# Attention's products with V: full precision in column tiles of 32, four units at a time

### What does this kernel compute?

```python
scores = jnp.einsum('bqhgd,bkhd->bhgqk', q, k) * scale
attn = jax.nn.softmax(scores, axis=-1)
out = jnp.einsum('bhgqk,bkhd->bqhgd', attn, v)
...
x = x + tanh(g_xattn) * (out @ Wo)
x = x + tanh(g_ffn) * ffn(layernorm(x))      # W_gate, W_up, W_down, hidden width 2752
```

### What does the change do?

V stays in full precision (`vc`) and is neither split nor spread out by GpSimd. P is copied from PSUM once, by VectorE, into `pt` in full precision, which has room for four pairs. The products with V run in full precision with 32 columns of V each, at the column tile of their head, and the four products of a pair write four different ranges of partitions. They are issued for four units at once, at every fourth step. The output is copied and split for four units at a time. The diff, cut to its core:

```diff
-        pt_h = at("pt_h", [P, 2, 4, 2 * P], F32R, o_x1)
-        pt_l = at("pt_l", [P, 2, 4, 2 * P], F32R, o_x1 + 8192)
+        pt = at("pt", [P, 4, 4, 2 * P], F32, o_x1)
...
-        vc_h = at("vc_h", [P, NB, 2 * P], F32R, o_vc)
-        vc_l = at("vc_l", [P, NB, 2 * P], F32R, o_vc + 4096)
+        vc = at("vc", [P, NB, 2 * P], F32, o_vc)
...
-            def build_vp(m):
-                a, b = m // NB // 2, m % NB
-                for vp, vc in ((vp_h, vc_h), (vp_l, vc_l)):
-                    dst = bass.AP(vp, (m % 2) * 4 * P, [[8 * P, P], [P + HD, 4], [1, HD]])
-                    ins = nc.gpsimd.tensor_copy(dst, vc[:, b, a * P:(a + 1) * P].rearrange("p (j d) -> p j d", j=4).bitcast(F32))
-                ins.then_inc(vp_built, 1)
...
-                copy(vc_h[:, b, :], ps[:, b % 2, 2 * P:4 * P]).then_inc(v_hi, 1)
+                copy(vc[:, b, :], ps[:, b % 2, 2 * P:4 * P]).then_inc(v_ready, 1)
...
-            def pt_out(g, n):
-                m, gi = n // 2, n % 2
-                act.wait_ge(pt_done, g * UNITS + (n + 1))
-                if m >= 2:
-                    act.wait_ge(pv_done, g * PAIRS + (m - 1))
-                copy(pt_h[:, m % 2, :, gi * P:(gi + 1) * P],
-                     ps[:, 3 + n % 2, :].rearrange("p (j q) -> p j q", j=4)).then_inc(pt_hi, 1)
...
-            def o_out(g, m):
-                k, b = m // NB, m % NB
-                act.wait_ge(pv_done, g * PAIRS + (m + 1))
-                copy(qo_h[:, 2 * k:2 * k + 2, b * P:(b + 1) * P],
-                     ps[:, 5, 0:2 * P].rearrange("p (g q) -> p g q", g=2)).then_inc(o_hi, 1)
+            def o_out(g, r):
+                k, b = r // 2, r % 2 * 2
+                act.wait_ge(pv_done, g * FOURS + (r + 1))
+                copy(qo_h[:, 2 * k:2 * k + 2, b * P:(b + 2) * P].rearrange("p g (b q) -> p b g q", b=2),
+                     ps[:, 5, :].rearrange("p (b g q) -> p b g q", b=2, g=2)).then_inc(o_hi, 1)
...
-            def v_out(G, b):
-                dve.wait_ge(v_hi, G * NB + (b + 1))
-                minus(vc_l[:, b, :], ps[:, b % 2, 2 * P:4 * P], vc_h[:, b, :]).then_inc(v_lo, 1)
...
             def pt_out(g, n):
                 m, gi = n // 2, n % 2
-                dve.wait_ge(pt_hi, g * UNITS + (n + 1))
-                where = (slice(None), m % 2, slice(None), slice(gi * P, (gi + 1) * P))
-                minus(pt_l[where], ps[:, 3 + n % 2, :].rearrange("p (j q) -> p j q", j=4), pt_h[where]).then_inc(pt_lo, 1)
+                dve.wait_ge(pt_done, g * UNITS + (n + 1))
+                if n >= 8:
+                    dve.wait_ge(pv_done, g * FOURS + (n // 4 - 1))
+                nc.vector.tensor_copy(pt[:, m % 4, :, gi * P:(gi + 1) * P],
+                     ps[:, 3 + n % 2, :].rearrange("p (j q) -> p j q", j=4)).then_inc(pt_ready, 1)
...
-            def weigh_values(g, m):
-                pe.wait_ge(pt_lo, g * UNITS + (2 * m + 2))
-                pe.wait_ge(vp_built, g * PAIRS + (m + 1))
-                if m >= 1:
-                    pe.wait_ge(o_lo, g * PAIRS + m)
-                for j in range(4):
-                    ins = three(ps[:, 5, 0:2 * P], vp_h[:, m % 2, j, :], vp_l[:, m % 2, j, :],
-                                pt_h[:, m % 2, j, :], pt_l[:, m % 2, j, :], j == 0, j == 3)
+            def weigh_values(g, r):
+                pe.wait_ge(pt_ready, g * UNITS + (4 * r + 4))
+                if r >= 1:
+                    pe.wait_ge(o_lo, g * FOURS + r)
+                for m in (2 * r, 2 * r + 1):
+                    k, b = m // NB, m % NB
+                    for j in range(4):
+                        head = slice(HD * j, HD * j + HD)
+                        ins = pe.matmul(ps[head, 5, m % 2 * 2 * P:(m % 2 + 1) * 2 * P],
+                                        vc[:, b, k // 2 * P + HD * j:k // 2 * P + HD * j + HD],
+                                        pt[:, m % 4, j, :], start=True, stop=True, tile_position=(0, HD * j))
                 ins.then_inc(pv_done, 1)
...
-                    if n >= 6 and n % 2 == 0:
-                        weigh_values(g, (n - 6) // 2)
+                    if n >= 8 and n % 4 == 0:
+                        weigh_values(g, (n - 8) // 4)
```

More of the change, by code:

```diff
@@ L31 @@
 UNITS = NB * NH * GQ
-PAIRS = UNITS // 2
+FOURS = UNITS // 4
 H2 = P // 2
@@ L141, in gated_cross_attention_ffn @@
         ct_raw = at("ct_raw", [P, 2, K8 * P], F32, o_vp)
-        vp_h = at("vp_h", [P, 2, 4, P], F32R, o_vp)
-        vp_l = at("vp_l", [P, 2, 4, P], F32R, o_vp + 4096)
         end = [o_small]
@@ L240, in gated_cross_attention_ffn @@
         q_hi, q_lo = sem("q_hi"), sem("q_lo")
-        pt_hi, pt_lo = sem("pt_hi"), sem("pt_lo")
+        pt_ready = sem("pt_ready")
         o_hi, o_lo = sem("o_hi"), sem("o_lo")
-        v_hi, v_lo = sem("v_hi"), sem("v_lo")
+        v_ready = sem("v_ready")
         k_hi, k_lo = sem("k_hi"), sem("k_lo")
@@ L259, in gated_cross_attention_ffn @@
         kb_zero = sem("kb_zero")
-        vp_zero = sem("vp_zero")
         kb_first = sem("kb_first")
         kb_in = [sem(f"kb_in{c}") for c in range(2)]
-        vp_built = sem("vp_built")
         maxed = sem("maxed")
@@ L448, in body @@
                     load_wc(g, 11)
-                sp.wait_ge(pv_done, g * PAIRS + PAIRS)
+                sp.wait_ge(pv_done, g * FOURS + FOURS)
                 if not last:
@@ L717, in body @@
                 nc.gpsimd.memset(kb_l[:, :, :].bitcast(F32), 0.0).then_inc(kb_zero, 1)
[L718 to L725, removed]
                 for n in range(UNITS):
@@ L731, in body @@
                     nc.gpsimd.tensor_tensor(p, p, r, ALU.mult).then_inc(normed, 1)
[L732 to L736, removed]
                 if not last:
@@ L789, in weight_sums @@
                 else:
-                    pool.wait_ge(pv_done, NG * PAIRS)
+                    pool.wait_ge(pv_done, NG * FOURS)
                 a11, a12 = fraw[par][:, 0, 0:HALF], fraw[par][:, 0, HALF:D]
@@ L963, in body @@
                 for n in range(STEPS + 1):
[L964 to L967, removed]
+                    if n >= 9 and n % 4 == 1:
+                        o_out(g, (n - 9) // 4)
                     if n < UNITS:
@@ L1261, in pt_out, with o_out @@
                 m, gi = n // 2, n % 2
-                dve.wait_ge(pt_hi, g * UNITS + (n + 1))
-                where = (slice(None), m % 2, slice(None), slice(gi * P, (gi + 1) * P))
-                minus(pt_l[where], ps[:, 3 + n % 2, :].rearrange("p (j q) -> p j q", j=4), pt_h[where]).then_inc(pt_lo, 1)
[L1266 to L1270, removed]
+                dve.wait_ge(pt_done, g * UNITS + (n + 1))
[3 more added lines that the diff above has]
+                     ps[:, 3 + n % 2, :].rearrange("p (j q) -> p j q", j=4)).then_inc(pt_ready, 1)
+            def o_out(g, r):
+                k, b = r // 2, r % 2 * 2
+                dve.wait_ge(o_hi, g * FOURS + (r + 1))
+                hi, lo = (qo[:, 2 * k:2 * k + 2, b * P:(b + 2) * P].rearrange("p g (b q) -> p b g q", b=2) for qo in (qo_h, qo_l))
+                minus(lo, ps[:, 5, :].rearrange("p (b g q) -> p b g q", b=2, g=2), hi).then_inc(o_lo, 1)
             def stats1(G, t, src):
@@ L1352, in body @@
                             split_wr(g, i)
-                    if n >= 7 and n % 2 == 1:
-                        m = (n - 7) // 2
-                        o_out(g, m)
+                    if n >= 9 and n % 4 == 1:
+                        o_out(g, (n - 9) // 4)
                     if 3 <= n < UNITS + 3:
@@ L1386, in body @@
                     normalise1(G, 3, next_x(3))
-                    v_out(G, 0)
                     split_ct(G, 2)
                     split_wc(G, 0)
-                    v_out(G, 1)
                     split_ct(G, 3)
@@ L1395, in body @@
                     split_wc(G, 1)
-                    v_out(G, 2)
                     k_out(G, 1)
@@ L1399, in body @@
                     xt_out(G, 3)
-                    v_out(G, 3)
                     k_out(G, 2)
@@ L1561, in _ @@
             normalise1(0, 0, x1[:, 0, :])
-            v_out(0, 0)
             normalise1(0, 1, x1[:, 1, :])
@@ L1568, in _ @@
             dve.wait_ge(tg_ready, 1)
-            v_out(0, 1)
             normalise1(0, 3, x1[:, 3, :])
@@ L1573, in _ @@
             xt_out(0, 0)
-            v_out(0, 2)
             k_out(0, 1)
@@ L1580, in _ @@
             split_wc(0, 1)
-            v_out(0, 3)
             k_out(0, 2)
@@ L1672, in scores @@
                 if n == 1:
-                    pe.wait_ge(v_lo, g * NB + NB)
+                    pe.wait_ge(v_ready, g * NB + NB)
                 elif n == 2:
@@ L1687, in transpose_p @@
                 if n >= 2:
-                    pe.wait_ge(pt_lo, g * UNITS + (n - 1))
+                    pe.wait_ge(pt_ready, g * UNITS + (n - 1))
                 for j in range(4):
@@ L1711, in kv @@
                 if b >= 2:
-                    pe.wait_ge(v_lo, G * NB + (b - 1))
+                    pe.wait_ge(v_ready, G * NB + (b - 1))
                 for k in ks:
```

(6 more changed lines are left out.)

### What did one profiled run look like?

The page is one execution under the profiler, slowest core; times in us unless marked ns, Lnnn a source line. Parts: engine busy times, 40 slices in busy tenths (PEclk is TensorE's granted clock), DMA queues, the critical chain, the costliest instruction groups (busy, mean ns, idle before and its releaser), DMA issues.

```text
span 1971.4 us, 28273 instructions
## 1 busy us (share of the span) xinstructions
PE 1942.0 (99%) x9568; PEld 1632.8 (83%) x9568; DVE 1257.7 (64%) x1766; ACT 887.0 (45%) x2109; POOL 898.5 (46%) x768
## 2 busy tenths in 40 slices
PE   7999999999999999999999999999999999999999
PEld 6888888888888888888888878888888888887887
DVE  7777776876777685555555557775555555545565
ACT  4882685387368453333333334443333333333333
POOL 2440342144134558888888611213667576540000
PEclk9999999999999999999999999999999999999999
DMA  5216324322523335454453787663223223248665
GB/s 203 82 51 232 96 60 182 125 83 93 192 77 132 121 112 178 147 186 147 161 184 136 251 277 238 209 221 117 107 100 113 86 100 117 96 154 275 217 216 190
DMA packets 125953, 298.84 MB, mean 152 GB/s; under 512 B 12704, under 2 KB 21920, under 8 KB 120480
## 3 DMA queue, kind: packets, MB, share of 16 engines
q1 hardware_dynamic: 125568, 297.06, 44.2%
q10 hardware_dynamic: 288, 0.52, 0.1%
HBM read 221.25 MB, written 71.57 MB: 149 GB/s over the span
## 4 chain that ended last, share of the span: by engine, by line
PE 83%; DVE 6%; ACT 4%; DMA 3%; POOL 2%; issue 1%; SPq 0%; POOLq 0%; ACTq 0%; DVEq 0%
PE ps L1640 26%; PE ps L1642 26%; PE ps L1641 26%; ACT pb L945 2%; PE ps L1690 2%; PE ps L1682 1%; PE ps L1681 1%; DMA xo<-x1d 1%; DMA raw<-ws 1%; DVE qo_l L1234 1%; DVE qo_h L1234 1%; DVE wc_l L1198 1%; DVE kb_h L1248 1%; PE ps L1855 1%; ACT wc_h L888 1%
## 5 line engine op out<-in xcount | busy, mean ns | idle before, releaser
L1640 PE MATMUL ps<-xop_h,w_h 128*128 128x512 f32 x1208 | 471.8, 391 | 0.0
L1642 PE MATMUL ps<-xop_h,w_l 128*128 128x512 f32 x1208 | 470.1, 389 | 0.0
L1641 PE MATMUL ps<-xop_l,w_h 128*128 128x512 f32 x1208 | 470.0, 389 | 0.0
L1198 DVE TENSOR_TENSOR bl<-raw,bh 128x1024 fp32r<-128x1024 f32 x154 | 197.9, 1293 | 144.1 <-ACT bh L888 144.1
L888 ACT ACTIVATE bh<-raw 128x1024 fp32r<-128x1024 f32 x154 | 163.1, 1061 | 230.9 <-PE ps L1642 211.4
L1642 PEld LDWEIGHTS ps<-xop_h,w_l 128*128 128x128 f32 x1208 | 226.7, 188 | 47.0
L1640 PEld LDWEIGHTS ps<-xop_h,w_h 128*128 128x128 f32 x1208 | 226.8, 188 | 46.6 <-DVE cc L1448 0.3
L1641 PEld LDWEIGHTS ps<-xop_l,w_h 128*128 128x128 f32 x1208 | 226.8, 188 | 46.5
L1198 DVE TENSOR_TENSOR w_l<-fraw,w_h 128x512 fp32r<-128x512 f32 x130 | 135.4, 1042 | 185.8 <-ACT w_h L888 185.8
L1640 PE MATMUL ps<-bh 128*128 128x512 f32 x616 | 243.9, 396 | 5.6 <-DVE xo L1539 3.5
L1642 PE MATMUL ps<-bh,bl 128*128 128x512 f32 x616 | 240.7, 391 | 0.0
(11 more groups left out here) (166 smaller groups left out, 3902.9 us busy)
## 6 DMA issues: line engine op xcount, KB each, us to landing
fraw<-in_wf SPq DMA_DIRECT2D x42, 1024.0 KB, 4.9
raw<-hs SPq DMA_DIRECT2D x154, 256.0 KB, 3.0
hs<-hsum SPq DMA_DIRECT2D x22, 1280.0 KB, 5.7
raw<-ws SPq DMA_DIRECT2D x110, 256.0 KB, 3.7
wc_raw<-in_wc SPq DMA_DIRECT2D x44, 512.0 KB, 4.2
dw<-in_wd SPq DMA_DIRECT2D x11, 1024.0 KB, 7.7
hs<-hb SPq DMA_DIRECT2D x44, 256.0 KB, 2.1
raw<-in_wd SPq DMA_DIRECT2D x44, 256.0 KB, 3.9
```

The costliest lines, as they stand in the source:

```text
L1198: return nc.vector.tensor_tensor(out, whole, hi.bitcast(F32), ALU.subtract)
L1640: pe.matmul(out, w_hi_, m_h, start=first, stop=False, skip_group_check=goes_on)
L1641: pe.matmul(out, w_hi_, m_l, start=False, stop=False, skip_group_check=goes_on)
L1642: return pe.matmul(out, w_lo_, m_h, start=False, stop=last, skip_group_check=goes_on)
```

### How fast was the old version?

| | before |
|---|---|
| median of 3 runs | 1975.92 us (1974.8 to 1978.11) |
| the profiled execution, its own time | 1973.73 us |
| its span in the profile | 1971.4 us |
| TensorE matmul busy | 1942.0 us (99%) |
| VectorE busy | 1257.7 us (64%) |
| ScalarE busy | 887.0 us (45%) |
| GpSimd busy | 898.5 us (46%) |
| TensorE's share of the chain that ended last | 83% |

### Did it help?

Run time went down by 2.7%.

The changed kernel takes 1921.55 us as the median of four runs (1920.4 to 1923.01); the kernel before took 1975.36 us. The ratio is 0.9726, with a 95% interval from 0.9709 to 0.9742: 53.8 us less.

A forecast was written before the change was run, and what follows sets the result against it. The prediction took TensorE to set the pace in the attention steps. From 1975.9 us it took 63 us for shorter products with V and added 10 us for new waits: 1923 us, range 1907 to 1997 us.

The forecast's parts named there:

- The mechanism of the prediction: In the attention's products with V, four heads run side by side on different partitions, two rounds per four units.
- its sum of 1923 us: Whole kernel: 1975.9 us before, less 63 us for shorter products with V, plus 10 us for new waits.
- two of its terms: In the attention: 63 us less from the products with V, and 10 us taken off for new waits.
- TensorE sets the pace in the attention steps: Attention steps: TensorE has nothing idle between transposes, products with V and next scores; the products hold it about 95 us.
- the four heads overlap: Products with V: four heads side by side in two rounds, 1.0 us per four units against 3.0 us before.
- products that do not overlap: Slower case, products with V: eight of 0.45 us take 3.6 us per four units; 1996 us, chance of slower 0.28.
- The size of the products: Products with V: a full-precision stream guessed at three to four old 0.12 us streams, 0.36 to 0.48 us.
- The products before: Old products with V on TensorE: 1.52 us for two units, 3.0 us for four, about 95 us over 64 pairs.
- the gross gain: Products with V over 32 fours: 32 us in place of 95 us, 63 us less.
- What is not kept: Last ten steps of a group, where engines come close: 10 us of the gain taken off for new waits.
- ScalarE's lost copy: Attention units: ScalarE loses a 0.61 us copy per unit, while VectorE only trades a 0.69 us subtraction for a copy.
- the stretch that it quoted: Attention from 71.5 to 120 us, about 16 units: VectorE busy 36.28 of 48.50 us, 2.3 us a unit.

### Why was the prediction right?

The main cause of the 53.8 us is that four products on four column tiles of TensorE, 32 columns of its array each, run side by side. The products with V of four units take TensorE 1.00 us; sent to one tile they take 3.57 us and the kernel takes 1996.59 us instead of 1921.55 us. The mechanism of the prediction is right. That its sum of 1923 us came so close is luck in part: two of its terms were wrong by about 9 us each and cancel.

**That TensorE sets the pace in the attention steps.** Right. In twelve steps of the second group of sequences TensorE was busy for all of 36.24 us before and for all of 31.18 us after.

**That the four heads overlap.** Right, and it decides the sign. For products that do not overlap the prediction gave 1996 us; with all of them sent to one tile the kernel took 1996.59 us. With full precision kept and the tiles taken away, so that each product takes the whole array, it took 1985.44 us, 11 us more than before. In the Trainium skill, "TensorE: Matmul & The Clock Gate" (Part 3, measured speedup) gives 2.38 times for three column tiles; the traces agree in kind, with 3.57 us on one tile against 1.00 us on four, 3.6 times.

**The size of the products.** The prediction guessed 0.36 to 0.48 us for one product in full precision and 1.0 us for four units with loads and switching. Measured: two instructions of 0.22 us, 0.44 us for a product on one tile, but 1.19 us for four units with the switch. The Trainium skill's "FP8 and Floating Point Precision" (TensorE Precision Notes) states four passes for true float32; the traces agree, with 0.44 us against 0.12 us for the same 256 columns in float32r, 3.7 times.

**The products before.** They were taken at 1.52 us a pair, 3.0 us for four units, about 95 us in all. Measured by what they added to four steps it was 2.88 us, 92 us in all: the 1.52 us held 0.08 us that the scores after the transposes cost in any step. So the gross gain was 32 times (2.88 - 1.19), 54 us, where the prediction had 63 us: 9 us too much.

**What is not kept.** The prediction took off 10 us for new waits in the last ten steps of a group. Such waits came: over the whole attention of the kernel after, TensorE waits 4.6 us for VectorE's copy of P and 3.6 us for GpSimd's normalised P, 8.2 us in all. This is one of them, in the timeline of the kernel after:

```profile
109.27 0.60 PE L1642 MATMUL ps<-ident,pb 128*128 128x128 f32 x4
109.32 1.82 DVE L1161 TENSOR_TENSOR wr_l<-wr_raw,wr_h 128x1024 fp32r<-128x1024 f32 x1 [0.38 <-ACT wr_h L861]
...
111.06 0.68 DVE L1224 COPY pt<-ps 128x512 f32<-128x512 f32 x1
...
111.89 0.63 PE L1642 MATMUL ps<-ident,pb 128*128 128x128 f32 x4 [0.85 <-DVE pt L1224]
```

VectorE is held by a split of the output weights until 111.06 us, its copy of P comes late, and TensorE's next transposes stand idle for 0.85 us on it. But the kernel before had waits too, which the prediction did not count: 8.9 us in which the products with V stood waiting for VectorE's split of the output of the pair before. One of them:

```profile
292.27 0.35 PE L1640 MATMUL ps<-pt_h,vp_h 128*128 128x256 f32 x1 [1.41 <-DVE qo_l L1198]
```

The change ends these, old and new waits make up for each other, and nothing is taken off the 54 us. With the products issued by pairs, most of the new waits go (2.5 us in the attention) and the extra switches cost about as much: 1921.61 us.

**What the prediction passed over.** It compared TensorE's 2.55 us a unit after the change (2.60 us measured) with VectorE's 2.3 us, and named ScalarE's lost copy only in passing. In the stretch that it quoted ScalarE was busy 42.23 of 48.50 us, 2.6 us a unit, as much as TensorE needs after the change. With the copy put back the kernel took 1937.6 us, with ScalarE busy 30.78 of 31.71 us in twelve steps. So 16 us of the gain hang on the change taking that copy away, together with the chain that it makes longer.

### What carries over to other kernels?

Where a product has no more than 32 output columns a head, try four of them on four column tiles: here eight products took 1.00 us on four tiles against 3.57 us on one. That paid even in full precision, which on the whole array was slower than the three-part split, 1985.44 us against 1974.16 us. Before counting on such a gain, divide the busy time of every engine in the stretch by its units and compare it with the new pace: the next slowest engine, here ScalarE, can cap it. Count the waits that a change ends as well as those that it brings; here 8.9 us went and 8.2 us came. Grouping short bursts saves the switch, but here it gave that back in waits for other engines.

### What was not expected of the hardware?

The order of the products on the tiles made no difference: with both products of a head written one after the other, 1920.24 us and again four instructions under way 0.1 us after the first began, although products on one tile follow each other at 0.22 us. Taken together, the engine began products of other tiles while earlier ones in the written order still waited for theirs. The Trainium skill, in "TensorE: Matmul & The Clock Gate" (Part 3, what overlaps), says that matmuls start and end in the order of the program; the measurement differs in the starts, as far as the records, which do not name the tile, can tell. Products on tiles begin 0.53 us after the start of the transposes in front of them, where scores on the whole array begin 0.36 us after: 0.17 us for the switch. Full-precision products on the whole array begin 0.44 us after the same transposes, so a part of the 0.17 us may come without tiles.
